# Another order of the setup work around the first two batches of an attention and FFN kernel

**Profiler page.** How to read it: one execution, slowest core, us unless ns; L and a number is a source line. 1 busy time by engine, 2 the same in 40 slices (tenths; PEclk the granted TensorE clock), 3 DMA queues, 4 the chain that set the end, 5 groups by cost and what they waited for, 6 DMA issues and landing times.

```text
span 360.2 us, 7522 instructions
## 1 busy us (share of the span) xinstructions
PE 313.4 (87%) x2321; PEld 251.0 (70%) x2321; DVE 312.0 (87%) x804; ACT 222.2 (62%) x444; POOL 173.7 (48%) x261
## 2 busy tenths in 40 slices
PE   0499789799999899999999999999999999787732
PEld 0336547678888788887878787878888888586520
DVE  2977999999989899999998989998999999966564
ACT  3347987465666667676767676767585856453400
POOL 5201423337372828282828282828282827272620
PEclk9999999999999999999999999999999999989985
DMA  7980187727170909191929191819191909080002
GB/s 244 266 298 1 54 153 130 141 52 143 44 151 16 203 28 174 46 177 45 159 63 167 52 169 46 174 47 174 50 171 52 170 12 164 18 148 0 31 0 87
DMA packets 36451, 38.88 MB, mean 108 GB/s; under 512 B 8760, under 2 KB 27452, under 8 KB 36412
## 3 DMA queue, kind: packets, MB, share of 16 engines
q1 hardware_dynamic: 36044, 38.14, 49.9%
q10 hardware_dynamic: 368, 0.27, 0.3%
HBM read 16.89 MB, written 4.72 MB: 60 GB/s over the span
## 4 chain that ended last, share of the span: by engine, by line
PE 70%; issue 3%; DVE 3%; DMA 2%; ACT 1%; SPq 1%; POOL 0%; ACTq 0%; DVEq 0%
PE bank L1330 34%; PE bank L1447 13%; PE bank L1416 4%; PE bank L1594 4%; PE bank L1427 3%; PE bank L1428 3%; PE bank L1604 2%; PE bank L1501 2%; PE bank L1466 2%; DMA k_stack<-k_lo 2%; PE bank L1496 2%; PE bank L1564 1%; SPq L377 1%; DVE finals L1051 1%; ACT prob_store L750 1%
## 5 line engine op out<-in xcount | busy, mean ns | idle before, releaser
L1447 PE MATMUL bank<-v_aug,prob_store 128*128 128x66 f32 x512 | 68.2, 277 | 3.4 <-ACT prob_store L750 3.4
L517 POOL TENSOR_TENSOR k_lo<-wkv_raw,k_hi 128x448 f16<-128x448 f32 x16 | 16.8, 1047 | 107.0 <-issue 99.1
L1447 PEld LDWEIGHTS bank<-v_aug,prob_store 128*128 128x128 f32 x512 | 64.0, 194 | 5.6 <-ACT prob_store L750 4.4
L1062 DVE TENSOR_REDUCE neg_max<-bank 128x4 f32<-128x448 f32 (+1 forms) x128 | 45.2, 416 | 5.8 <-PE bank L1416 5.4
L761 ACT ACTIVATE wkv_raw<-bank,affine 128x448 f32<-128x448 f32 (+1 forms) x32 | 22.4, 749 | 39.6 <-PE bank L1496 39.3
L750 ACT ACTIVATE prob_store<-bank,exp_scale 128x512 f32<-128x512 f32 x64 | 41.6, 677 | 6.4 <-PE bank L1428 6.4
L536 POOL TENSOR_TENSOR finals<-seg_out 128x128 f32<-128x128 f32 x64 | 34.4, 546 | 13.0 <-DVE seg_out L1075 12.9
L1427 PE MATMUL bank<-q_stack,k_stack 128*128 128x128 f16 x256 | 34.7, 222 | 1.9 <-ACT maxT L612 1.9
L1428 PE MATMUL bank<-maxT,sel 128*128 128x128 bf16 x256 | 34.5, 222 | 0.0
L1427 PEld LDWEIGHTS bank<-q_stack,k_stack 128*128 128x128 f16 x256 | 26.8, 106 | 6.1 <-issue 3.9
L1075 DVE TENSOR_TENSOR seg_out<-bank,rden 128x256 f32<-128x256 f32 x64 | 27.2, 424 | 3.8 <-POOL finals L536 1.4
(11 more groups left out here) (211 smaller groups left out, 860.8 us busy)
## 6 DMA issues: line engine op xcount, KB each, us to landing
x_in<-in_x SPq DMA_DIRECT2D x16, 256.0 KB, 3.1
q_stack<-q_hi SPq DMA_DIRECT2D x32, 128.0 KB, 3.8
q_stack<-q_lo SPq DMA_DIRECT2D x32, 128.0 KB, 4.8
k_stack<-k_hi SPq DMA_DIRECT2D x32, 128.0 KB, 3.3
k_stack<-k_lo SPq DMA_DIRECT2D x32, 128.0 KB, 4.5
out<-finals SPq DMA_DIRECT2D x16, 256.0 KB, 2.7
y_dcaT<-in_x SPq DMA_DIRECT2D x8, 256.0 KB, 3.7
x_res<-in_x SPq DMA_DIRECT2D x8, 256.0 KB, 3.2
```

Of the source, the lines that this page charges most:

```text
L1062: v.tensor_reduce(neg_max[:, HG * gr:HG * (gr + 1), seg], s4[:, :, lo:hi], AX.X, ALU.max, negate=True).then_inc(max_ready.sem, 1)
L1447: last = mm(bank[6 + gr % 2][:, VW * h:VW * (h + 1)], probs[:, gr % 2, h], v_aug[:, Bt.parity, HG * gr + h], start=True, stop=True)
```

**Starting point.**

- time, median of 3 runs: 363.45 us (363.25 to 366.77)
- the profiled execution: 362.07 us, span 360.2 us
- TensorE (PE) busy: 313.4 us, 87%
- VectorE (DVE) busy: 312.0 us, 87%
- ScalarE (ACT) busy: 222.2 us, 62%
- GpSimd (POOL) busy: 173.7 us, 48%
- chain that ended last: 70% PE, 3% issue, 3% DVE

**Reference program.**

```python
def _ln(t, w, b):
    m = jnp.mean(t, axis=-1, keepdims=True)
    v = jnp.var(t, axis=-1, keepdims=True)
    return (t - m) * jax.lax.rsqrt(v + EPS) * w + b
...
kv_dca = (y_dca @ Wkv_dca + bkv_dca).reshape(b, DCA, 2, H, HD)
k_dca = _ln(kv_dca[:, :, 0], kn_dca_w, kn_dca_b)
v_dca = kv_dca[:, :, 1]
q = _ln((x @ Wq + bq).reshape(b, s1, H, HD), qn_w, qn_b)
kv = jnp.concatenate([y_main @ Wk + bk, y_main @ Wv + bv], axis=-1)
kv = kv.reshape(b, s2, H, 2 * HD)
k = _ln(kv[..., :HD], kn_w, kn_b)
v = kv[..., HD:]
ctx = _attn(qT, k.transpose(0, 2, 1, 3), v.transpose(0, 2, 1, 3))
...
ctx_dca = _attn(qT, k_dca.transpose(0, 2, 1, 3), v_dca.transpose(0, 2, 1, 3))
...
return ctx @ Wo + bo
...
x = x + _L0_xattn_ref(_layernorm(x, axis=-1), ctx_1024, ...)
x = x + _L0_ffn_ref(_layernorm(x, axis=-1), L0_ffn_kernel, L0_ffn_bias)
```

**Change tried.** All of it lies in the setup, in steps -2 to 0. TensorE's q product of batch 0 goes between the two halves of the DCA keys, the DCA values are made by halves, around the k product of batch 1, and the product of the output bias and the FFN scale transposes come later. VectorE does the head products of batch 0 ahead of the DCA scales, and the head products of batch 1 ahead of the output bias and the column maxima. ScalarE's copies and magnitudes follow. No instruction is new and none is dropped.

```diff
--- before.py
+++ after.py
@@ -662,17 +662,18 @@
                 for c, into in ((2, prob_store[:, 1]), (3, fk_mag)):
                     s.activation(into, fk_raw[:, c], ACT.Abs).then_inc(fkmag_ready.sem, 1)
 
+            def setup_copied(j):
+                act.wait_ge(kvdca_ready.sem, j + 1)
+                copy(kv_dca[:, j, 0], bank[4 + j][:, :]).then_inc(kvdca_copied.sem, 1)
+
             def setup_squares():
-                for j in range(2):
-                    act.wait_ge(kvdca_ready.sem, j + 1)
-                    copy(kv_dca[:, j, 0], bank[4 + j][:, :]).then_inc(kvdca_copied.sem, 1)
+                setup_copied(1)
                 act.wait_ge(kvdca_copied.sem, 2)
                 s.activation(dca_sq[:], kv_dca[:, :, 0], ACT.Square).then_inc(dcasq_ready.sem, 1)
 
-            def setup_values():
-                for j in range(2):
-                    act.wait_ge(kvdca_ready.sem, j + 3)
-                    copy(kv_dca[:, j, 1], bank[7 - j][:, :]).then_inc(kvdca_copied.sem, 1)
+            def setup_values(j):
+                act.wait_ge(kvdca_ready.sem, j + 3)
+                copy(kv_dca[:, j, 1], bank[7 - j][:, :]).then_inc(kvdca_copied.sem, 1)
 
             def setup_heads():
                 act.wait_ge(dcass_ready.sem, 1)
@@ -771,6 +772,7 @@
                     if not N.second():
                         heads(N)
                     if N.first():
+                        setup_squares()
                         act.wait_ge(tiles_made.sem, 7)
                     act.wait_ge(*v_ready.of(N))
                     if N.has(2):
@@ -790,12 +792,17 @@
                         setup_keys()
                         setup_weights()
                 if N is not None:
+                    normed(kT_ready, 6, MAIN, 2, k_n, kn_ready, klo_ready)
                     if N.first():
-                        setup_dca(0)
-                    normed(kT_ready, 6, MAIN, 2, k_n, kn_ready, klo_ready)
+                        setup_heads()
                     normed(qT_ready, 2, P, 0, q_n, qn_ready, qlo_ready)
                     high(k_hi, k_n, kn_ready, MAIN, kstack_in, khi_ready)
                     high(q_hi, q_n, qn_ready, P, qstack_in, qhi_ready)
+                    if N.first():
+                        setup_dca(0)
+                        setup_values(0)
+                        setup_columns()
+                        setup_values(1)
                 if Bt is not None:
                     act.wait_ge(*maxP_ready.of(Bt))
                     if Bt.has(1):
@@ -808,11 +815,9 @@
                         for n, made in ((1, bank[1]), (0, bank[7])):
                             act.wait_ge(bias_made.sem, 2 - n)
                             copy(bias_full[:, n], made[:, :]).then_inc(bias_copied.sem, 1)
-                        setup_squares()
+                        setup_copied(0)
                         squared_keys()
                         token_statistics()
-                        setup_columns()
-                        setup_heads()
                 if N is not None and N.first():
                     setup_dca(1)
                 if L is not None and not L.second():
@@ -844,9 +849,8 @@
                 if N is not None and N.first():
                     heads(A)
                     setup_wo()
-                    setup_values()
+                    setup_selectors()
                     setup_ffn()
-                    setup_selectors()
                 if D is not None and not final(D):
                     act.wait_ge(*yrnd_ready.of(D))
                     if D.has(1):
@@ -1161,12 +1165,10 @@
                                         ).then_inc(taillo_ready.sem, 1)
                 if N is not None and not N.second():
                     if N.first():
-                        setup_scales()
-                        setup_dca(0)
+                        setup_affine()
                     head_products(N)
                     if N.first():
-                        setup_dca(1)
-                        setup_pairs()
+                        setup_squares()
                 if Bt is not None and Bt.first():
                     setup_ffn_bias()
                 if A is not None:
@@ -1192,10 +1194,11 @@
                 if A is not None:
                     if A.first():
                         low_queries()
+                        biased_keys()
                         setup_norms()
-                        setup_affine()
-                        biased_keys()
-                        setup_squares()
+                    elif N.first():
+                        setup_scales()
+                        setup_dca(0)
                 if Bt is not None and Bt.first():
                     low_query()
                     low_output()
@@ -1246,8 +1249,9 @@
                     v.reciprocal(f_small[:, 13:14], row_scale(D)).then_inc(yscale_steps.sem, 1)
                 if N is not None:
                     if N.first():
+                        setup_dca(1)
+                        setup_pairs()
                         biased_keys()
-                        setup_output()
                         setup_columns()
                 if Bt is not None and final(Bt):
                     normalise(0)
@@ -1294,8 +1298,9 @@
                 if N is not None:
                     if N.first():
                         head_means(A)
+                        head_products(A)
+                        setup_output()
                         setup_maxima()
-                        head_products(A)
                     maxima(0)
                     maxima(1)
                 if C is not None and final(C):
@@ -1343,23 +1348,22 @@
                                   ident[:])
                 last.then_inc(ydcaT_ready.sem, 1)
 
-            def setup_keys():
+            def setup_keys(j):
 
                 pe.wait_ge(ydcaT_copied.sem, 1)
                 pe.wait_ge(wd_centred.sem, 1)
-                for j in range(2):
-                    for c in range(YC):
-                        mm(bank[4 + j][:, :], y_dcaT[:, j, c, :], wd_raw[:, c, 0, :], start=c == 0, stop=False)
-                    mm(bank[4 + j][:, :], ones3[0:3, :], bias_split[:, 2], start=False, stop=True).then_inc(kvdca_ready.sem, 1)
-
-            def setup_values():
-                pe.wait_ge(out_bias_ready.sem, 1)
-                for j in range(2):
-                    if j:
-                        pe.wait_ge(*kn_ready.of(Batch(0)))
-                    for c in range(YC):
-                        last = mm(bank[7 - j][:, :], y_dcaT[:, j, c, :], wd_raw[:, c, 1, :], start=c == 0, stop=c == YC - 1)
-                    last.then_inc(kvdca_ready.sem, 1)
+                for c in range(YC):
+                    mm(bank[4 + j][:, :], y_dcaT[:, j, c, :], wd_raw[:, c, 0, :], start=c == 0, stop=False)
+                mm(bank[4 + j][:, :], ones3[0:3, :], bias_split[:, 2], start=False, stop=True).then_inc(kvdca_ready.sem, 1)
+
+            def setup_values(j):
+                if j:
+                    pe.wait_ge(*kn_ready.of(Batch(0)))
+                else:
+                    pe.wait_ge(bias_copied.sem, 2)
+                for c in range(YC):
+                    last = mm(bank[7 - j][:, :], y_dcaT[:, j, c, :], wd_raw[:, c, 1, :], start=c == 0, stop=c == YC - 1)
+                last.then_inc(kvdca_ready.sem, 1)
 
             def setup_biases():
                 pe.wait_ge(bias_split_ready.sem, 48)
@@ -1397,7 +1401,7 @@
 
             def setup_output():
                 pe.wait_ge(wo_in.sem, 16)
-                pe.wait_ge(bias_copied.sem, 2)
+                pe.wait_ge(kvdca_copied.sem, 3)
                 pe.wait_ge(bv_sum_ready.sem, 1)
                 for c in range(XC):
                     last = mm(bank[7][:, :], bv_sum[:, c:c + 1].to_broadcast([P, P]), wo_raw[:, c, :],
@@ -1451,8 +1455,6 @@
                 if Bt is not None:
                     if Bt.first():
                         pe.wait_ge(sel_made.sem, 2)
-                if N is not None and N.first():
-                    setup_output()
                 if A is not None:
                     p = A.parity
                     pe.wait_ge(*xn_ready.of(A))
@@ -1490,7 +1492,8 @@
                     if N.first():
                         pe.wait_ge(affine_ready.sem, 2)
                         pe.wait_ge(bv_sum_ready.sem, 1)
-                        setup_dca(0)
+                    if N.second():
+                        pe.wait_ge(kvdca_copied.sem, 4)
                     pe.wait_ge(*kt_ready.of(N))
                     for c in range(XC):
                         last = tr(bank[6][:, P * c:P * c + MAIN], k_t[0:MAIN, P * c:P * (c + 1)], ident[0:MAIN, 0:MAIN])
@@ -1518,8 +1521,10 @@
                     split_product(bank[3][0:MAIN, :], yT_hi, yT_lo, wk_hi, wk_lo, range(YC), MAIN).then_inc(k_ready.sem, 1)
                     if A.first():
                         setup_biases()
-                        setup_keys()
-                        setup_columns()
```

(11 more changed lines are left out.)

**Effect.** Change in run time: +1.1%.

The changed kernel took 368.33 us (median of 6 runs, 365.97 to 371.67), the kernel before 363.86 us (median of 6). The ratio is 1.0113, with a 95% interval of 1.0064 to 1.0162: slower by some 4 us. The ratios in this document leave out the slowest executions of each kernel, so they are not the quotients of the medians beside them. In later runs on another occasion, against 13 runs of the kernel before, the ratio was 1.0132 (1.0031 to 1.0234). The 368.33 us are just beyond the predicted range of 361.3 to 368.0 us, on the side that was forecast. The range was worked out from the 363.45 us of the three earlier runs of the kernel before; on that base the ratio of 1.0113 gives 367.6 us, just inside it.

The account below looks back on a forecast made before the run. The prediction took VectorE's passage through the setup as the bound. Its delays, 1.2 + 0.4 + 0.6 = 2.2 us, of which 1.7 us was taken over the earlier 363.45 us, gave 365.2 us, range 361.3 to 368.0 us.

Parts of the forecast that it names:

- VectorE sets the pace: From 41 us to 69 us VectorE was said to be nearly gapless, with ScalarE 2.77 us behind it at one key square.
- The first batch gains: In the setup, the q_hi copy of batch 0 was placed at about 36.5 us instead of 40.37 us.
- The sum over k of batch 1 comes at 46.9 us: VectorE's sum over k in the setup was placed 1.2 us later than its 45.71 us in the kernel before.
- 3.4 us of added work of ScalarE: Between q_hi and batch 1's squares, ScalarE gets two DCA passes, two magnitudes and two value copies, about 3.4 us with overlaps.
- 1.7 us of added waits: Ahead of batch 1's squares, ScalarE was given about 1.7 us of waiting for VectorE's and TensorE's new order.
- The column maxima no longer fill the wait for Ln and Exp: On VectorE behind the sum over k, the wait for ScalarE's Ln and Exp is left unfilled, about 0.4 us.
- the output bias adds 0.6 us: On VectorE the output bias now stands behind the second batch's products, adding 0.6 us before the first score maxima.
- The first score maxima come 2.2 us later: On VectorE at the end of the sum: 1.2 + 0.4 + 0.6 = 2.2 us later.
- The sum ends at the first score maxima: Nothing behind the first score maxima on VectorE was said to be able to take back the 2.2 us.
- cut from 2.2 to 1.7 us for uncertainty: Of the 2.2 us at the first score maxima, 1.7 us was taken for the whole kernel, as the placements were uncertain.
- the three cases: Whole kernel time: faster by over 1% (chance 0.06), within 1% (0.82), slower by over 1% (0.12).

**Why the prediction was right in direction and short in size.**

**The main cause of the measured loss** is the order of the FFN column maxima, `fk_cols`. The change makes them on VectorE behind the head products of batch 1 and the output bias, 4.3 us later (51.71 against 47.39 us). TensorE's scale transposes read them, and in both kernels they stand ahead of the v product of batch 1. TensorE now waits 5.82 us in front of them, the v product runs late and at the half clock (0.50), ScalarE's copies and `yT_hi` come late, and VectorE stands for 2.26 us before `yT_lo`, the low part of the next batch's transposed context, which needs `yT_hi`. With the column maxima alone put back ahead of the head products, the way from VectorE's first reduction of wq (near 15.3 us) to the first context transposes took 53.72 us, against 57.67 in the changed kernel and 53.74 before. The kernel took 365.63 us, a ratio of 1.0043 to the kernel before, where a second set of the kernel before against itself gave 1.0049 and the changed kernel 1.0113 and 1.0132 in two sets.

How far this goes has two limits. The way came out as before by luck: with the maxima put back, VectorE was still 1.0 us later than before at its first score maxima, and its 1.1 us quicker `wo_lo`, the low part of the output weights, made up for it. And it is the account of the first pair of traces, one of each kernel. In a second pair the same waits stood (5.96 and 1.90 us), but the changed kernel lost 3.65 us already on the way from the first reduction of wq to VectorE's sum over k of batch 1 (the reduction of the squared keys, at 46.46 us in the first trace), against 0.96 us in the first pair. Its q product of batch 0 waited 1.55 us for `wq_lo` and ran at the low clock, while the kernel before had a quick start.

Point by point, with what the prediction said in front:

- VectorE sets the pace, and its lateness reaches the rest: right. The 3.72 us at the first context transposes are 3.73 us at the first copy of an FFN product.
- The first batch gains, and its `q_hi` copy comes at 36.5 us: right, measured 35.68 us against 40.37. And, as foretold, this gain was not there at the end of the setup.
- The sum over k of batch 1 comes at 46.9 us, 1.2 us later, by 3.4 us of added work of ScalarE and 1.7 us of added waits: it came at 46.46 us, 0.75 us later. From `q_hi` to the sum it was 10.78 us where the terms add up to 10.4. ScalarE's added passes, magnitudes and copies took 3.46 us where the term was 3.4, and it stood for 1.43 us before TensorE's transposes of the first half of the DCA keys and for 0.28 us before VectorE's work on the first two magnitudes, in sum 1.71 us. That the term of 1.7 us came out is luck, as the prediction took it from no row. What it did not see is that ScalarE's work does not hold the sum alone: with two magnitudes, 1.1 us, moved out of the way, the sum over k started at 46.32 us against 46.33, since TensorE's transposes of the second half of the DCA keys, which the change puts behind the q product of batch 1, end no sooner.
- The column maxima no longer fill the wait for Ln and Exp, 0.4 us, and the output bias adds 0.6 us: near. From the sum over k to the first score maxima it is 6.25 us against 5.49, so 0.76 us, where 1.0 had been added.
- The first score maxima come 2.2 us later: they came 1.5 us later (52.71 against 51.20 us). This part was a little too large.
- The sum ends at the first score maxima, with the words that nothing behind them on VectorE can take the lateness back: this is the step that failed, as the sum could not end there. The prediction followed VectorE alone behind the first maxima and took it for gapless. It did not follow who waits for `fk_cols`. From the first score maxima to `yT_lo` VectorE took 5.67 us, against 3.36 before and 3.35 with the column maxima put back: the missing 2.3 us. The words failed in the other direction as well, since `wo_lo` took back 1.11 us. The sum was then cut from 2.2 to 1.7 us for uncertainty, although the waits it had not seen could only add.
- The low clock behind an idle TensorE was not in the sum. It costs only together with the late `fk_cols`. With the wait filled by 24 other products, so that the data stayed late and the clock at 1.00, VectorE's wait before `yT_lo` was 0.20 us instead of 2.26 us. With the column maxima put back, the v product again ran at the low clock (0.50), and VectorE did not wait at all. Either one put right removes nearly all of this wait, so it can't be shared out between the two.
- Of the three cases the one with a chance of 0.12, slower by over 1%, came, and not the one with 0.82. The measured 1.13% lies close to the border, with an interval that reaches down to 0.64%.

So the 1.7 us of the forecast and the 3.7 us at the context transposes share their sign and part of their mechanism, 1.5 us at the first score maxima. The rest is a wait that the prediction had at nothing.

The balance in the first pair of traces: 0.96 us up to the sum over k, 0.76 us to the first score maxima, and 2.31 us to `yT_lo`; behind it 1.00 us more up to `wo_lo`, and 1.11 us less in it, and nothing in the rest. The changed kernel began 0.21 us sooner. In sum this is 3.72 us.

**What to carry to other kernels.**

When an item moves back on one engine, look for its reader on every other engine and ask what stands behind that reader in program order: here 1 us of work, the column maxima, moved back by 4.3 us on VectorE and made TensorE wait 5.8 us, with a product behind it that had been ready. Price a wait of TensorE twice, as time and as the clock at which the work behind it runs, and count the second only where somebody waits for that work: behind a wait of 2.25 us the same product ran at the low clock and cost nothing. And a gain ahead of a join is worth nothing if the other input of the join has not moved: `q_hi` of batch 0 came 4.7 us sooner, and the first context transposes 3.7 us later.

**What the runs showed of the hardware.**

- One program has quick and slow starts. Four matmuls of the DCA keys near 19 us took 3.78 us in one execution and 1.98 us in another, with the same program. The profile's granted clock reads 1.00 there in both, so it does not show the reason, though the slow ones take about twice as long, as at the low clock elsewhere. In the kernel before, the way from the first reduction of wq to the sum over k of batch 1 took 28.72 us with the quick start against 30.27 us, and this gain was gone at 168 us. In the changed kernel the quick start went with a wait of 1.55 us for `wq_lo`, after which the q product ran at 0.43 us a matmul (granted clock 0.50), and the same way took 32.37 us instead of 31.23.
- The length of a wait of TensorE did not settle the clock behind it. Behind 2.25 us the clock fell to 0.50 in one kernel, and behind 2.26 us it stayed at 1.00 in another that differs by two passes of ScalarE. Behind 4.50 us the next matmuls began at 1.00 and the clock fell within the following microsecond; in 5.82 us it fell during the wait.
- VectorE and GpSimd slow each other. `wo_lo` (128 x 2048, two inputs in SBUF) took 3.39 us in the kernel before, where it starts inside GpSimd's addition of `y_dcaT` and `out_bias`, and 2.28 us in the changed kernel, where that addition was over by then. VectorE's and GpSimd's rows, of the kernel before and then of the changed one:

```profile
58.72 3.39 DVE L923 TENSOR_TENSOR wo_lo<-wo_raw,wo_hi 128x2048 fp32r<-128x2048 f32 x1
58.10 1.85 POOL L583 TENSOR_TENSOR y_dca<-y_dcaT,out_bias 128x512 f32<-128x512 f32 x1
63.54 2.28 DVE L927 TENSOR_TENSOR wo_lo<-wo_raw,wo_hi 128x2048 fp32r<-128x2048 f32 x1
61.71 1.26 POOL L583 TENSOR_TENSOR y_dca<-y_dcaT,out_bias 128x512 f32<-128x512 f32 x1
```

  All eight traces fall into these two groups. `wo_lo` took 3.38 to 3.39 us in both traces of the kernel before and in the run with the v product first, where the addition took 1.75 to 1.85 us and was under way, and 2.28 us in the five others, where the addition took 1.26 to 1.29 us and was over. In the changed kernel the small cast of the maxima took 0.93 us beside GpSimd's `k_lo`, and 0.18 us in the kernel before. The Trainium skill names the pairing in GPSIMD Engine Reference, section 1. Specifications: GpSimd's SBUF interfaces are shared with VectorE, with contention for instructions that have two SBUF inputs. The traces agree for `wo_lo` with 1.1 us.
